# Front by token pairs, other PSUM banks for x and y, and a new written-out order in a four-stage hybrid kernel on eight cores

## The chip, the cores and the metric

One Trainium2 chip, all 8 cores, each with one sequence of a batch of eight; no core talks to another. The metric is the device time of the slowest core in microseconds (us). A core has five engines with queues of their own: PE (TensorE, matrix products and transposes into PSUM), DVE (VectorE), ACT (ScalarE), POOL (GpSimd), and SP, which here starts the transfers. They meet only through semaphores. The kernel uses eight PSUM banks of 512 float32 columns: three named G, two H, one DN, two S.

## What is computed

Per core, x is 512 tokens by 256. The reference, cut:

```python
x = x + attn_a(layernorm(x))     # s = ln W_spin + b; scores = (s W_J) s^T / 16, softmax, times s;
                                 # tanh(beta * (s + mean(s) W_global + local field))
x = x + ffn(layernorm(x))        # fp4 quantise-dequantise (blocks of 16) of x, weights and h;
                                 # silu(gate) * up, 704 wide, then down to 256
x = x + attn_b(layernorm(x))     # delta = mean over features of softplus(x W_delta + b);
                                 # h_t = exp(delta A) h + delta (x B), 16 states, scan over tokens;
                                 # y = h C + D x
x = x + ffn(layernorm(x))        # the same weights again
```

## The kernel before, in words

Tokens are four tiles t of 128. Everything is loaded once at the start, and the output tiles are stored at the end. The work is cut into small helper functions, one per step, and each engine's queue is a written-out list of calls, such as `a_sT(2)`, `f_gu(13)`. The list is the order on that engine. Every helper first waits on semaphores and at its end raises one, so the list order and the waits together decide the timing. Prefixes: `a_` attention, `w_` quantising and transposing the weights, `x_` normalising and quantising the input of a feed-forward (n = 0 to 3 the first, 4 to 7 the second), `f_` feed-forward, `s_` state space.

- *Front.* After warm-up products (`stay_warm`, L1549) TensorE transposes the normalised tiles in two token pairs: `a_lnT(p)` (L1333) writes both feature halves of pair p into one bank S[p], and ScalarE copies it whole (L502). `a_sT(i)` on TensorE (L1349) projects one half o of one pair p into H[o]; ScalarE's `a_sT(o)` (L507) copies a whole bank, so it needs both pairs. Everything behind (`a_eT`, `a_stok`, `a_gi`, `a_score`) waits for these copies.
- *Softmax.* `a_score(t)` fills S[t % 2]; VectorE takes the maximum (`a_nmax`), ScalarE the exponential (`a_exp`, L530), TensorE transposes (`a_probT`) and multiplies (`a_av`), VectorE mixes (`a_mix`), ScalarE takes the tanh. `tables(name)` switches ScalarE's function table if another is loaded; in `a_exp` it is called behind the wait for `a_nmax`.
- *Weights.* `w_max`, `w_s1`, `w_inv`, `w_y` and `w_shift` on VectorE, `w_code` and `w_copy` on ScalarE, `w_q` on GpSimd (one product over a whole piece, L320), `w_T` on TensorE.
- *Feed-forward.* `x_max` to `x_shift` quantise a tile, `x_q` scales it on GpSimd, `x_T` (L1434) transposes it in S[0] and `x_T`/`x_lo` split it into a high and a low part. `f_gu(3n + j)` is one third of the gate and up products of tile n, in bank G[j]. `f_silu`, `f_h`, `f_max`, `f_s1`, `f_inv`, `f_y`, `f_code`, `f_shift` and `f_q` make the quantised h; `f_hT` and `f_lo` transpose and split it in banks H, `f_down` multiplies, `f_add` adds to x.
- *State space.* `s_lnT` and `s_z` use bank S[1]; `s_bx`, `s_mean` and `s_y` use S[0], the bank of `x_T`. VectorE copies `delta` (L1029), ScalarE makes `dA` from it, VectorE `dBx`, the scan and the add (`s_add`). In the order before, these pieces stand among the products of the second feed-forward.

## Time and profile before

| what | value |
|---|---|
| time, median of 3 runs | 114.92 us (114.84 to 114.95) |
| profiled execution, its own time | 115.15 us |
| its span, slowest core (core 2) | 113.4 us; cores 111.9 to 113.4 |
| busy of TensorE, VectorE, ScalarE, GpSimd | 104.7, 91.8, 69.0, 61.8 us |
| granted TensorE clock, mean of a core | 0.998 to 1.000 |
| transfers | 4.02 MB read in the first 17 us, 0.52 MB written at the end |

Times within the profile count from the first instruction of the core. Each row of the timeline gives the start and the length of a run of like instructions, and in brackets the idle time in front of it with what ended that. A product's end is modelled, so it reaches a little past the start of the next.

### The profile page before, as it was taken

To read this page: it belongs to the slowest core of one execution; us is meant where nothing else is said; L and a number is where in the kernel's file an instruction comes from. 1 tells how busy PE (TensorE), PEld (TensorE's weight loads), DVE (VectorE), ACT (ScalarE), POOL (GpSimd) and SP (SyncE) were. 2 spreads that over 40 slices of the span, in tenths; PEclk is the share of its full clock that TensorE was granted. 3 is DMA by queue.
4 is the path that set the end of the run, shared out by engine and by line. 5 is a ranking of instruction groups with operands and counts; after the bars stand their busy time and mean duration, and the time that the engine had idled before them with its cause. 6 is when DMAs were issued, how large, how long until landed. Compare 5 with 4: busy or idle time off the path is not lost.

```text
span 113.4 us, 1974 instructions; the slowest of 8 cores (111.9 to 113.4 us)
## 1 busy us (share of the span) xinstructions
PE 104.7 (92%) x584; PEld 83.2 (73%) x584; DVE 91.8 (81%) x281; ACT 69.0 (61%) x159; POOL 61.8 (54%) x102
## 2 busy tenths in 40 slices
PE   4997889999999879999999999979999999999990
PEld 2366577556888568788889888955786877799990
DVE  0537996577689999999999849897899999989741
ACT  4024546858797767447864876757978753684410
POOL 4230006468645242679697686877063479798600
PEclk9999999999999999999999999999999999999999
DMA  3999950000000000000000000000000000000031
GB/s 99 194 284 318 313 209 0 0 0 6 0 3 3 0 0 0 0 0 6 3 0 0 0 0 6 3 0 0 0 0 0 6 0 0 3 0 34 15 98 46
DMA packets 2459, 4.67 MB, mean 41 GB/s; under 512 B 400, under 2 KB 912, under 8 KB 2448
## 3 DMA queue, kind: packets, MB, share of 16 engines
q1 hardware_dynamic: 2448, 4.54, 13.2%
q8 instruction: 5, 0.08, 0.3%
q14 instruction: 6, 0.05, 0.1%
HBM read 4.02 MB, written 0.52 MB: 40 GB/s over the span
## 4 chain that ended last, share of the span: by engine, by line
PE 56%; DVE 24%; ACT 9%; issue 5%; POOL 4%; POOLq 0%; DVEq 0%; ACTq 0%
PE gu_ps L1463 13%; PE side_ps L1389 6%; PE dn_ps L1496 6%; PE gu_ps L1550 6%; PE side_ps L1346 6%; PE side_ps L1496 4%; PE h_ps L1477 3%; PE h_ps L1346 3%; DVE h L981 2%; ACT L483 2%; DVE hmax L988 2%; PE side_ps L1545 2%; PE dn_ps L1409 2%; DVE wgu_lo L959 1%; ACT sT L512 1%
## 5 line engine op out<-in xcount | busy, mean ns | idle before, releaser
L1463 PE MATMUL gu_ps<-wgu_hi,xT_hi 128*128 128x512 f32 (+1 forms) x48 | 15.8, 411 | 1.2 <-DVE xT_lo L963 1.2
L326 POOL TENSOR_TENSOR wst<-wk,wscale 128x1024 f32<-128x1024 bf16 (+2 forms) x5 | 9.5, 1914 | 13.2 <-DVE wk L829 13.2
L364 POOL TENSOR_TENSOR hq<-hk,hs 128x512 f32<-128x512 bf16 (+1 forms) x16 | 12.6, 792 | 5.8 <-DVE hk L829 5.5
L1463 PE MATMUL gu_ps<-wgu_hi,xT_lo 128*128 128x512 f32 (+1 forms) x48 | 14.2, 377 | 0.0
L1463 PE MATMUL gu_ps<-wgu_lo,xT_hi 128*128 128x512 f32 (+1 forms) x48 | 14.2, 376 | 0.0
L338 POOL TENSOR_TENSOR h<-h,hinv 128x512 f32<-128x512 f32 (+1 forms) x16 | 12.3, 789 | 2.2 <-DVE hinv L1005 2.2
L353 POOL TENSOR_TENSOR xq<-xk,xs 128x256 f32<-128x256 bf16 x8 | 5.3, 663 | 13.1 <-DVE xk L829 13.1
L587 ACT ACTIVATE silu<-gu_ps 128x256 f32<-128x256 f32 (+1 forms) x24 | 8.6, 364 | 6.2 <-PE gu_ps L1463 6.1
L1496 PE MATMUL dn_ps<-wd_hi,hT_hi 128*128 128x256 f32 x36 | 10.9, 304 | 0.2 <-DVE hT_lo L970 0.2
L603 ACT ACTIVATE hT_hi<-h_ps 128x512 fp32r<-128x512 f32 (+1 forms) x16 | 7.6, 485 | 5.1 <-PE h_ps L1477 5.0
L1463 PEld LDWEIGHTS gu_ps<-wgu_hi,xT_hi 128*128 128x128 f32 x48 | 7.9, 188 | 3.4 <-DVE xT_lo L963 2.0
L595 ACT ACTIVATE hk<-h 128x512 uint16<-128x512 uint16 (+1 forms) x16 | 7.3, 490 | 4.6 <-POOL h L338 4.6
L1463 PEld LDWEIGHTS gu_ps<-wgu_hi,xT_lo 128*128 128x128 f32 x48 | 8.9, 188 | 1.5
L1463 PEld LDWEIGHTS gu_ps<-wgu_lo,xT_hi 128*128 128x128 f32 x48 | 8.9, 188 | 1.4
L1496 PE MATMUL dn_ps<-wd_hi,hT_lo 128*128 128x256 f32 x36 | 9.8, 279 | 0.0
L970 DVE SCALAR_TENSOR_TENSOR hT_lo<-h_ps,hT_hi 128x512 fp32r<-128x512 f32 (+1 forms) x16 | 8.3, 536 | 1.2 <-ACT hT_hi L603 1.0
L981 DVE SCALAR_TENSOR_TENSOR h<-silu,gu_ps 128x256 f32<-128x256 f32 (+1 forms) x24 | 9.0, 384 | 0.3 <-ACT silu L587 0.2
L988 DVE TENSOR_REDUCE hmax<-h 128x16 f32<-128x256 f32 (+1 forms) x24 | 8.7, 384 | 0.2
L1496 PE MATMUL dn_ps<-wd_lo,hT_hi 128*128 128x256 f32 x30 | 8.4, 279 | 0.0
L483 ACT ACT_TABLE_LOAD x6 | 7.7, 1283 | 0.8 <-PEq L1719 0.7
L1550 PE MATMUL gu_ps<-ident 128*128 128x512 f32 (+1 forms) x10 | 6.8, 859 | 1.5 <-POOL ident L383 1.5
L1409 PE MATMUL dn_ps<-stok,probT 128*128 128x256 f32 x32 | 7.8, 386 | 0.3 <-DVE sg L898 0.3
(134 smaller groups left out, 275.2 us busy)
## 6 DMA issues: line engine op xcount, KB each, us to landing
wst<-in_w_gate_up_dram SPq DMA_DIRECT2D x2, 512.0 KB, 6.8
wst<-in_w_down_dram SPq DMA_DIRECT2D x2, 352.0 KB, 9.6
X<-in_x_dram SPq DMA_DIRECT2D x2, 256.0 KB, 3.3
out_dram<-X SPq DMA_DIRECT2D x4, 128.0 KB, 1.9
wst<-in_w_gate_up_dram SPq DMA_DIRECT2D x1, 384.0 KB, 8.6
params<-in_small_dram SPq DMA_DIRECT2D x1, 272.0 KB, 9.7
wspT<-in_w_spin_t_dram SPq DMA_DIRECT2D x1, 256.0 KB, 5.1
wjT<-in_w_j_t_dram SPq DMA_DIRECT2D x1, 256.0 KB, 6.5
```

Of the source, the lines that this page charges most:

```text
L326: last = nc.gpsimd.tensor_tensor(blocks(wst[k][:, 0:n]), blocks(wk[k][:, 0:n].bitcast(BF16)), per_block(wscale[:, k, 0:nb], nb), ALU.mult)
L338: nc.gpsimd.tensor_tensor(blocks(h[:, s, at]), blocks(h[:, s, at]), per_block(hinv[:, s, b0:b1], b1 - b0), ALU.mult).then_inc(f_y_done, 1)
L364: last = nc.gpsimd.tensor_tensor(blocks(hq[:, s, at]), blocks(hk[:, s, at].bitcast(BF16)), per_block(hs1[:, s, b0:b1], b1 - b0), ALU.mult)
L483: nc.scalar.preload_act_table_set(name)
L587: nc.scalar.activation(silu[:, n % DEPTH, at], G[j][:, 0:at.stop - at.start], ACT.Silu).then_inc(f_silu_done, 1)
L981: nc.vector.scalar_tensor_tensor(h[:, s, at], silu[:, s, at], DOWN_V, G[j][:, width:2 * width], ALU.mult, ALU.mult).then_inc(f_h_done, 1)
L988: nc.vector.tensor_reduce(hmax[:, s, at.start // BLK:at.stop // BLK], blocks(h[:, s, at]), AX_X, ALU.max, apply_absolute_value=True).then_ ...
L1346: last = nc.tensor.matmul(to, weights[:, c, o * P:(o + 1) * P], src[:, c], start=(c == 0), stop=(c == C - 1))
L1409: last = nc.tensor.matmul(DN[:, 0:D], probT[:, t % 2, m], stok[:, m], start=(m == 0), stop=(m == T - 1))
L1463: last = nc.tensor.matmul(gu_ps[:, to], left[:, n % DEPTH, c], right[:, c, to], start=(k == 0 and c == 0), stop=(k == 2 and c == C - 1))
L1496: last = nc.tensor.matmul(down_bank(n)[:, 0:D], left[:, n % DEPTH, c], right[:, c], start=(c == 0 and k == 0), stop=(c == FULL and k == 1))
L1550: nc.tensor.matmul(G[0][:, 0:columns], ident[:], ident[:, 0:1].to_broadcast([P, columns]), start=True, stop=True)
```

## The change

The front goes by token pairs: each feature half of a pair's transposes gets a bank of its own (`LN = [S, G]`), ScalarE copies one half and VectorE the other; the projection of pair p goes to H[p] and is copied per pair and half, with a sum per pair that VectorE adds (`a_sum`). `a_eT` and `a_stok` wait only for their pair. In the second feed-forward, tiles 4 to 6 are transposed in H[0], and the state-space output y goes to H[1], one matrix product at a time. `delta` is copied by ScalarE. GpSimd's `w_q` is two products, `a_sg` four. All five lists are in a new order; cut to its core:

```diff
+        LN = [S, G]
...
+        def x_bank(n):
+
+            return H[0] if T <= n < LAST else S[0]
```

GpSimd's `w_q` and `a_sg`:

```diff
-                last = nc.gpsimd.tensor_tensor(blocks(wst[k][:, 0:n]), blocks(wk[k][:, 0:n].bitcast(BF16)),
-                                               per_block(wscale[:, k, 0:nb], nb), ALU.mult)
+                for half in range(2):
+                    b0, b1 = half * nb // 2, (half + 1) * nb // 2
+                    at = slice(b0 * BLK, b1 * BLK)
+                    last = nc.gpsimd.tensor_tensor(blocks(wst[k][:, at]), blocks(wk[k][:, at].bitcast(BF16)),
+                                                   per_block(wscale[:, k, b0:b1], b1 - b0), ALU.mult)
...
-            def a_sg():
+            def a_sg(t):
+                pool.wait_ge(a_stok_done, t // 2 + 1)
                 pool.wait_ge(a_gi_done, 1)
...
+                nc.gpsimd.tensor_tensor(sg[:, t], stok[:, t], gi[:], ALU.add).then_inc(a_sg_done, 1)
```

ScalarE's copies, and its list at the start, before the scores and at the end of the state-space part:

```diff
             def a_lnT(p):
...
+                act.wait_ge(a_lnT_ready, C * p + 1)
+                nc.scalar.activation(lnT[:, 0, p * PT:(p + 1) * PT], LN[p][0][:, 0:PT], ACT.Copy).then_inc(a_lnT_done, 1)
+
+            def a_sT(i):
+                p, o = divmod(i, C)
+                if i == 0:
                     act.wait_ge(small_loaded, 16)
...
+                act.wait_ge(a_sT_ready, C * p + C)
+                nc.scalar.activation(sT[:, o, p * PT:(p + 1) * PT], H[p][:, o * PT:(o + 1) * PT], ACT.Identity,
+                                     bias=bsp[:, o:o + 1], accum_out=sum_pair[:, p, o:o + 1]).then_inc(a_sT_done, 1)
...
+            def s_delta(t):
+                act.wait_ge(s_bx_ready, t + 1)
+                act.wait_ge(s_delta_ready, t + 1)
+                nc.scalar.activation(delta[:, t], S[0][0:NS, P:2 * P], ACT.Copy).then_inc(s_delta_done, 1)
...
             tables(EXP_LN)
+            tables(TANH_SILU)
             a_norm(0)
+            a_norm(2)
             a_lnT(0)
-            a_norm(2)
             a_lnT(1)
             a_sT(0)
             a_sT(1)
+            a_sT(2)
+            a_sT(3)
+            a_eT(0)
             w_code(0)
-            a_eT(0)
+            a_eT(1)
+            a_exp(0)
             a_stok(0)
+            a_gi()
+            w_code(1)
+            w_code(2)
+            w_copy(0)
             a_stok(1)
...
             a_exp(1)
...
+            s_delta(3)
+            s_dA(3)
             x_code(5)
             f_silu(12)
             x_T(5)
...
-            s_dA(3)
```

VectorE's new functions and its list at the start (its `s_delta` goes):

```diff
+            def a_lnT(p):
+                dve.wait_ge(a_lnT_ready, C * p + 2)
+                nc.vector.tensor_copy(lnT[:, 1, p * PT:(p + 1) * PT], LN[p][1][:, 0:PT]).then_inc(a_lnT2_done, 1)
+
+            def a_sum():
+                dve.wait_ge(a_sT_done, C * PAIRS)
+                nc.vector.tensor_tensor(sumT[:], sum_pair[:, 0], sum_pair[:, 1], ALU.add).then_inc(a_sum_done, 1)
...
+            a_bias(0)
             a_norm(1)
+            a_bias(1)
             a_norm(3)
-            a_bias(1)
+            a_lnT(0)
+            a_lnT(1)
             w_max(0)
```

TensorE's waits in `a_eT` (and in the same way `a_stok`), `s_bx` and `s_y`:

```diff
-                pe.wait_ge(a_sT_done, C)
+                pe.wait_ge(a_sT_done, C * h + C)
...
-                if t == 1:
-                    pe.wait_ge(s_done, 1)
+                if t >= 1:
+                    pe.wait_ge(s_dBx_done, t)
...
-                nc.tensor.matmul(S[0][:, D:2 * D], hs[:, t], cT, start=True, stop=True).then_inc(s_y_ready, 1)
+                if t == 0:
+                    pe.wait_ge(f_lo_done, 2 * T)
+                else:
+                    pe.wait_ge(s_done, t)
+                nc.tensor.matmul(H[1][:, 0:D], hs[:, t], cT, start=True, stop=True).then_inc(s_y_ready, 1)
```

TensorE's new list, front and middle: `a_lnT(0)`, `a_lnT(1)`, `a_sT(0..3)`, `a_eT(0)`, `a_eT(1)`, `a_score(0)`, `a_gi`, `a_stok(0)`, `a_stok(1)`, `a_score(1)`, `w_T(0)`, `w_T(1)`, `a_probT(0)`, `a_score(2)`, `a_score(3)`, `a_probT(1)`, `a_av(0)`, ...; later `f_down(6)`, `s_lnT(2)`, `f_down(7)`, `s_z(4)`, `s_z(5)`, `s_y(0)`, `s_bx(1)`, `s_mean(1)`, `s_lnT(3)`, `s_bx(2)`, `s_mean(2)`, `s_z(6)`, `s_z(7)`, `s_y(1)`, `s_y(2)`, `s_bx(3)`, `x_T(4)`, `s_mean(3)`, `f_gu(12)`, `f_gu(13)`, `s_y(3)`, `x_T(5)`, ... Before, the middle read `s_z(4)`, `s_z(5)`, `s_y(1)`, `s_lnT(3)`, `x_T(4)`, `s_z(6)`, `s_z(7)`, `s_bx(2)`, `s_mean(2)`, `f_gu(12)`, `s_y(2)`, `f_gu(13)`, `x_T(5)`, `f_gu(14)`, `s_bx(3)`, `s_mean(3)`, `f_gu(15)`, `s_y(3)`, ...

VectorE's new list around y: `s_add(0)`, `x_stats(4)`, `x_aggr(4)`, `s_norm(3)`, `s_dBx(1)`, `s_sp(2)`, `x2_norm(0)`, `x_max(4)`, `s_scan(1)`, `x_s1(4)`, `x_inv(4)`, `s_dBx(2)`, `x_y(4)`, `s_scan(2)`, `s_add(1)`, `x_shift(4)`, `x_stats(5)`, `x_aggr(5)`, `s_add(2)`, `x_stats(6)`, `s_sp(3)`, `x_lo(4)`, ... GpSimd's around the last `w_q` of the front: `x_veps(0)`, `x_rstd(0)`, `w_q(3)`, `x_q(0)`.

## Rows read from the trace of the kernel before

**Rows 1.** The page, busy time, share of the span and instructions per engine.
```profile
PE 104.7 (92%) x584; PEld 83.2 (73%) x584; DVE 91.8 (81%) x281; ACT 69.0 (61%) x159; POOL 61.8 (54%) x102
```

**Rows 2.** Busy time by stretch: PE, PEld, DVE, ACT, POOL, clock, DMA.
```profile
45.00:57.00 12.00, 12.00 (x64) 9.93 (x63) 11.61 (x41) 7.56 (x22) 8.52 (x12) 1.00 0.01 2
...
80.00:90.00 10.00, 9.95 (x51) 7.32 (x48) 9.25 (x33) 8.41 (x17) 3.55 (x7) 1.00 0.01 2
```

**Rows 3.** Timeline of TensorE, front: start, length, line, out, in, count.
```profile
8.13 0.60 PE L1340 MATMUL side_ps<-ident,lnA 128*128 128x128 f32 x4
...
10.82 2.84 PE L1346 MATMUL h_ps<-lnT,wspT 128*128 128x256 f32 x12
14.54 0.66 PE L1371 MATMUL gu_ps<-ident,sT 128*128 128x128 f32 x4 [0.87 <-ACT sT L512]
15.03 3.62 PE L1346 MATMUL side_ps<-sT,wjT 128*128 128x256 f32 x16
...
18.92 1.88 PE L1389 MATMUL side_ps<-sT,eT 128*128 128x512 f32 x4
...
29.26 1.04 PE L1421 MATMUL gu_ps<-ident,wst 128*128 128x128 f32 x8
...
40.41 0.73 PE L1463 MATMUL gu_ps<-wgu_hi,xT_hi 128*128 128x512 f32 x2 [0.93 <-DVE xT_lo L963]
```

**Rows 4.** Timeline of ScalarE, front.
```profile
9.27 0.59 ACT L493 ACTIVATE lnA<-X,bias_a,rstd_a 128x256 f32<-128x256 f32 x1
...
13.49 0.19 ACT L512 ACTIVATION_READ_ACCUMULATOR sT<-h_ps,params 128x1 f32 x1
...
22.65 0.84 ACT L559 ACTIVATE wk<-wst 128x768 uint16<-128x768 uint16 x1
...
29.89 1.08 ACT L564 ACTIVATE wgu_hi<-gu_ps 128x512 fp32r<-128x512 f32 x2 [0.66 <-PE gu_ps L1421]
31.00 1.28 ACT L483 ACT_TABLE_LOAD   x1
32.29 0.91 ACT L549 ACTIVATE sg<-sg,params 128x256 f32<-128x256 f32 x2
```

**Rows 5.** Timeline of VectorE, the operation that releases f_gu(0).
```profile
39.94 0.42 DVE L963 SCALAR_TENSOR_TENSOR xT_lo<-side_ps,xT_hi 128x256 fp32r<-128x256 f32 x1
```

**Rows 6.** Groups by shape: busy us, mean ns of one, idle before.
```profile
L886 DVE TENSOR_REDUCE nmax<-side_ps 128x1 f32<-128x512 f32 x4 | 2.7, 674 | 3.6 <-PE side_ps L1389 3.6
...
L646 ACT ACTIVATE dA<-delta,negA 16x128 f32<-16x128 f32 x4 | 1.6, 397 | 1.3 <-DVE delta L1032 1.3
...
L1032 DVE COPY delta<-side_ps 16x128 f32<-16x128 f32 x4 | 1.1, 270 | 0.1
```

**Rows 7.** Timeline of TensorE from the state-space middle to the end.
```profile
74.53 1.16 PE L1346 MATMUL side_ps<-lnTS,wdlT 128*128 128x128 f32 x8
76.59 0.70 PE L1545 MATMUL side_ps<-params,hs 128*128 128x256 f32 x2 [0.91 <-DVE hs L1047]
...
80.31 0.73 PE L1463 MATMUL gu_ps<-wgu_hi,xT_hi 128*128 128x512 f32 x2
...
85.22 0.60 PE L1531 MATMUL side_ps<-lnTS,params 128*16 128x128 f32 x4
...
96.51 0.73 PE L1463 MATMUL gu_ps<-wgu_hi,xT_hi 128*128 128x512 f32 x2 [0.28 <-DVE xT_lo L963]
...
110.34 0.28 PE L1496 MATMUL side_ps<-wd_hi,hT_lo 128*128 128x256 f32 x1
```

**Rows 8.** Timeline of ScalarE, the load in front of dA(3).
```profile
85.64 1.28 ACT L483 ACT_TABLE_LOAD   x1
```

**Rows 9.** Timeline of GpSimd and VectorE, products and a shift beside one.
```profile
25.98 3.42 POOL L326 TENSOR_TENSOR wst<-wk,wscale 128x1024 f32<-128x1024 bf16 x2 [1.47 <-DVE wk L829]
...
57.29 1.53 POOL L338 TENSOR_TENSOR h<-h,hinv 128x512 f32<-128x512 f32 x2
...
58.40 0.49 DVE L829 TENSOR_SCALAR hk<-hk 128x192 uint16<-128x192 uint16 x1
```

More of the change, by code:

```diff
@@ L395, in _ @@
             w_q(0)
-            a_sg()
+            a_sg(0)
             w_q(1)
+            a_sg(1)
             w_q(2)
-            w_q(3)
+            a_sg(2)
+            a_sg(3)
             x_veps(0)
             x_rstd(0)
+            w_q(3)
+            x_q(0)
             x_veps(1)
             x_rstd(1)
-            x_q(0)
-            x_q(1)
             x_veps(2)
             x_rstd(2)
+            x_q(1)
             x_veps(3)
@@ L423, in _ @@
             f_q(4)
+            f_q(5)
             s_veps(0)
@@ L655, in _ @@
             a_sT(1)
+            a_sT(2)
+            a_sT(3)
+            a_eT(0)
             w_code(0)
-            a_eT(0)
+            a_eT(1)
+            a_exp(0)
             a_stok(0)
+            a_gi()
+            w_code(1)
+            w_code(2)
+            w_copy(0)
             a_stok(1)
-            a_eT(1)
-            s_expA()
-            w_code(1)
-            a_gi()
-            a_exp(0)
-            w_code(2)
             a_exp(1)
             a_probT(0)
-            a_probT(1)
+            w_copy(1)
+            s_expA()
             w_code(3)
             a_exp(2)
+            a_probT(1)
             a_exp(3)
-            w_copy(0)
-            w_copy(1)
             a_tanh(0)
-            a_tanh(1)
             a_probT(2)
@@ L1108, in _ @@
-            x_aggr(1)
             w_lo(3)
             x_max(0)
+            a_add(1)
             x_s1(0)
+            a_mix(2)
+            x_inv(0)
+            x_y(0)
+            x_stats(1)
+            a_add(2)
+            x_shift(0)
+            w_lo(4)
+            x_aggr(1)
+            x_stats(2)
+            a_mix(3)
+            x_aggr(2)
+            w_lo(5)
             x_bias(1)
-            x_inv(0)
-            a_mix(2)
-            x_y(0)
+            x_lo(0)
+            a_add(3)
@@ L1154, in _ @@
-            x_lo(2)
-            s_negA()
-            f_s1(0)
-            x_shift(3)
-            f_inv(0)
+            x_max(3)
+            f_s1(0)
+            f_inv(0)
+            w_lo(7)
+            x_lo(2)
+            f_h(3)
+            x_s1(3)
+            f_max(3)
+            x_inv(3)
             f_h(4)
             f_h(5)
-            f_max(3)
+            f_shift(0)
+            x_y(3)
             f_max(4)
@@ L1561, in _ @@
             a_lnT(0)
+            a_lnT(1)
             a_sT(0)
-            a_lnT(1)
             a_sT(1)
@@ L1566, in _ @@
             a_sT(3)
-            a_stok(0)
             a_eT(0)
             a_eT(1)
-            a_stok(1)
             a_score(0)
             a_gi()
+            a_stok(0)
+            a_stok(1)
             a_score(1)
-            a_score(2)
-            a_probT(0)
-            a_probT(1)
-            a_score(3)
-            a_av(0)
             w_T(0)
             w_T(1)
-            a_av(1)
+            a_probT(0)
+            a_score(2)
+            a_score(3)
+            a_probT(1)
+            a_av(0)
             a_probT(2)
             a_probT(3)
+            a_av(1)
             w_T(2)
@@ L1592, in _ @@
             f_gu(0)
+            f_gu(1)
+            w_T(7)
             x_T(1)
-            f_gu(1)
             f_gu(2)
             f_gu(3)
+            x_T(2)
             f_gu(4)
-            x_T(2)
             f_gu(5)
-            w_T(7)
+            w_T(8)
             f_gu(6)
             f_gu(7)
+            f_hT(0)
             x_T(3)
             f_gu(8)
-            w_T(8)
-            f_hT(0)
+            w_T(9)
             f_gu(9)
             f_hT(1)
-            w_T(9)
             f_gu(10)
@@ L1619, in _ @@
             f_down(3)
+            f_hT(5)
             s_z(0)
             s_z(1)
+            s_bx(0)
             f_down(4)
-            s_bx(0)
-            f_hT(5)
+            f_down(5)
+            s_lnT(1)
             f_hT(6)
+            f_hT(7)
+            s_z(2)
+            s_z(3)
             s_mean(0)
-            s_lnT(1)
-            f_down(5)
-            s_z(2)
-            f_hT(7)
-            s_z(3)
+            f_down(6)
+            s_lnT(2)
+            f_down(7)
+            s_z(4)
+            s_z(5)
             s_y(0)
-            f_down(6)
-            f_down(7)
-            s_lnT(2)
             s_bx(1)
             s_mean(1)
-            s_z(4)
-            s_z(5)
-            s_y(1)
             s_lnT(3)
-            x_T(4)
+            s_bx(2)
+            s_mean(2)
             s_z(6)
             s_z(7)
-            s_bx(2)
-            s_mean(2)
+            s_y(1)
+            s_y(2)
+            s_bx(3)
+            x_T(4)
+            s_mean(3)
             f_gu(12)
-            s_y(2)
             f_gu(13)
+            s_y(3)
             x_T(5)
             f_gu(14)
-            s_bx(3)
-            s_mean(3)
             f_gu(15)
-            s_y(3)
+            x_T(6)
             f_gu(16)
-            x_T(6)
             f_gu(17)
```

390 lines of the change are left out of this document (185 added, 205 removed).

## The prediction

> **What bounds the kernel now.** I read the page's share per engine first: TensorE holds 92% of the span, VectorE 81%, the others about half [rows 1]. The split into stretches comes next, because an average hides where two engines are full together: from 45 to 57 us TensorE is busy for 12.00 of 12.00 and VectorE for 11.61 [rows 2]. There neither can be hurried by the other, so a lead gained before is carried through, and none is gained. The gain must come from places where TensorE's queue waits. So I went through its timeline and marked waits and work that is done early or late. The first region is the front, up to the first gate/up product f_gu(0) at 40.41 [rows 3]; the second is the state-space middle, up to f_gu(12) at 80.31 and on to 96.51 [rows 7]. After 96.51 TensorE runs nearly unbroken to its last product at 110.34 [rows 7].
>
> **Step 1, the front by pairs.** Now ScalarE makes its second normalise a_norm(2) only at 9.27, after the first copy [rows 4], so a_lnT(1) is late; and both a_sT copies wait for the last projection, after which TensorE waits 0.87 us before a_stok(0) at 14.54 [rows 3]. In the new order a_norm(2) stands right behind a_norm(0) and its a_bias(1) moves ahead of VectorE's second norm, so all four normalised blocks exist before the warm-up lets a_lnT(0) start at 8.13 [rows 3]. From there by hand:
> - eight transposes at 0.13 (1.04 for eight [rows 3]): 8.13 to 9.2. Each pair's copy is now two halves of 256 columns, ScalarE and VectorE side by side. ScalarE's lies between 0.40 (16x128 [rows 6]) and 0.54 (512 columns: two in 1.08 [rows 4]); VectorE's between 0.27 (128 columns [rows 6]) and 0.42 (256 from PSUM [rows 5]). I take 0.40 for both, the ends nearest in width; the first pair's are hidden by a_lnT(1). At the outer ends this moves the stage by 0.2.
> - sixteen projection passes at 0.24 (2.84 for twelve [rows 3]): 9.2 to 13.1.
> - a_eT(0), eight passes at 0.225 (3.62 for sixteen [rows 3]): it needs only pair 0, whose two copies end near 12.5, so 13.1 to 14.9. Pair 1's copies, about 0.4 and a 0.19 accumulator read each [rows 4], end at 14.3 and are hidden by it. a_eT(1): to 16.7. a_score(0) starts at 16.7, against 18.92 [rows 3]. By 18.92 the kernel before has also done both a_stok (eight transposes, about 0.9), which still come here. Lead: 2.2 - 0.9 = 1.3, and 1.5 if the transposes are hidden in part; I take 1.4.
>
> **Step 2, a table load takes half of it back.** The new ScalarE list loads the tanh table after the exp table at the start, so the first a_exp must load the exp table again, and in a_exp that load stands behind the wait for a_nmax(0). a_score(0) ends at 18.4, a_nmax(0) takes 0.67 [rows 6] to 19.1, the load 1.28 [rows 4] to 20.4, the exponential with its read 0.8 to 21.2. Behind it on ScalarE are a_stok(0), a_gi, w_code(1), w_code(2), w_copy(0), a_stok(1) and only then a_exp(1): 0.5 + 0.3 + 1.0 + 0.8 (768 columns in 0.84 [rows 4]) + 0.5 + 0.5 is 3.6, each counted without the 0.1 by which neighbours overlap. So a_exp(1) ends at 25.5. TensorE's list up to a_score(3), which needs it (a_gi, both a_stok, a_score(1), w_T(0), w_T(1), a_probT(0), a_score(2)), ends at 24.9. It waits 0.6 to 0.7, and the lead is 0.8 from there. Without a load on this path the wait vanishes; with more than one load's length it grows one for one.
> The row has no drain: the copies ahead of the load at 31.00 end at 30.97 and the next ACTIVATE starts at 32.29 [rows 4]. The Trainium skill (ScalarE: Activation LUTs, "What ACT_TABLE_LOAD costs") adds a drain of some 1.4 us to each switch; by it the lead here would be about -0.6, by the row 0.8. This trace does not agree, so the sum goes by the row.
>
> **Step 3, to f_gu(0) and through the full stage.** The tanh, residual, statistics and quantising of x(0) come in the same sequence, and VectorE stays full. Its xT_lo at 39.94 [rows 5] releases f_gu(0) at 40.41; walked through the new lists, this comes at 39.5: a lead of 0.9, which the full stage carries. The GpSimd edits cost nothing here. A whole w_q pair of 1024 and 768 columns took 3.42 together, and halves of 512 take at most 1.06 [rows 9], so a split adds about 0.15, five times 0.75; the latest, w_q(3), ends near 35.2, and x_q(0) behind it is not wanted before 37.1. That 1.9 is its cover; without it x_q(0) and f_gu(0) go late one for one. a_sg in four parts is hidden in the same way by the waits for a_mix.
> What halves may return: VectorE's 192-column shift at 58.40 took 0.49 and ended with the GpSimd product that ran from 57.29 to 58.82 [rows 9]. The Trainium skill (SBUF — State Buffer, "Who interferes with whom") states that such a pair excludes one another for a whole instruction; the row bears it out. The worth is below 0.3 for a few shifts, in the range and not in the sum.
>
> **Step 4, the middle.** Now s_bx(1) waits for s_add(0), s_bx(2) and s_bx(3) for x_lo(4) and x_lo(5), because x transposes, B-products, means and y all use S[0]. TensorE waits 0.91 for scan 1 at 76.59 [rows 7]. The pieces of token tiles 2 and 3 lie between products of the second feed-forward. In the new lists x transposes use H[0] and y uses H[1]; s_bx(t) waits only for s_dBx(t-1), and ScalarE copies delta. The copy costs 0.28 to 0.40 there against 0.27 on VectorE [rows 6]: four times at most 0.13 more on one chain, and four times 0.2 less on VectorE's queue. I take 0.38, like the dA of the same shape. H[1] is single: s_y(t) waits for s_add(t-1), and s_y(1), s_y(2) stand almost together on TensorE. What is queued behind s_y(2) is s_bx(3), x_T(4), s_mean(3), f_gu(12).
> Walking the lists: s_z(4) and s_z(5) now end at 75.7 [rows 7] with s_bx(1) and s_mean(1) done (1.1). The new list puts those two behind s_y(0) (0.6), so s_y(0) ends at 75.7 - 0.9 - 1.1 less a little, 73.5, and the two at 74.6. s_lnT(3) waits for VectorE, which has s_add(0), statistics and norm of 0.4 each in front: 0.4, to 75.2. s_bx(2), s_mean(2), s_z(6), s_z(7): 2.2, to 77.4; s_y(1) to 78.0. s_y(2) waits for s_add(1), and that for scan 2: s_mean(2) at 76.3, delta and dA 0.8, product, x_y(4) and scan 1.1, the add 0.4, which is 78.6: 0.65. s_y(2), s_bx(3), x_T(4): to 80.0. s_mean(3) waits for s_sp(3): from 77.4 seven ScalarE steps of 0.33 and one VectorE add, 80.4: 0.4. With the mean it is 81.0. These 1.5 of waits take the place of those now from 75.7 to 80.3. f_gu(12) starts at 81.0, later than 80.31, but s_bx(3), s_mean(3) and s_y(2) are already done: 0.6, 0.6 and 0.7 with their drains [rows 7], 1.7 from start to start. So the lead is still 80.3 + 1.7 - 81.0 = 1.0.
>
> **Step 5, the tail.** From f_gu(12) to the last product TensorE now takes 110.34 + 0.28 - 80.31 = 30.3 [rows 7]. Less the 1.7, it is 28.6. Also the transposes before 96.51 end early and f_gu(21) waits for xT_lo(7): 0.28 by the row [rows 7], about 0.4 with the drain of the transposes in front. That chain hangs on scan 3, whose dA stood behind the table load at 85.64 [rows 8]; the new list makes dA(3) before any silu of the second feed-forward, so that from there on one switch of tables is left of three. I give 0.4 back: 28.2. The end is 81.0 + 28.2 = 109.2 against 110.6.
>
> **Sum.** 1.4 of step 1, -0.6 of step 2, +0.1 between there and f_gu(0), +0.1 in the middle, +0.4 in the tail: 1.4. The profiled execution took 115.15 with a span of 113.4, 0.23 above the median shown; I take the difference from the median: 114.92 - 1.4 = 113.5.
>
> **Rivals.**
> - More: ScalarE's other work hides the table load, and the middle's waits halve (-0.8). Then the lead is 2.1 to 2.6: 112.6. For it: the 1.5 of waits is a sum of three estimates. Against: the load stands behind the wait for a_nmax(0).
> - Part only: the front holds but the middle gives it back. f_gu(12) at 81.6 and none of the tail's 0.4: 81.6 + 28.6 = 110.2, 114.5. For it: VectorE is full to 9.25 of 10 us in 80 to 90 [rows 2].
> - Same: a table switch on the path of a_exp(1) costs one load length more than the row, by a drain ahead of it. Front lead -0.5, then +0.5 from middle and tail: 114.9. Against: the row of the load at 31.00, with nothing between it and its neighbours [rows 4]. The Trainium skill (ScalarE: Activation LUTs, "What ACT_TABLE_LOAD costs") is what states such a drain.
> - Slower: the single bank H[1]. Place: s_y(2) on TensorE, s_add(1) on VectorE. Four TensorE steps in a row (s_y(1), s_y(2), s_mean(3), f_gu(12)) each wait for VectorE's one queue. If its operations in front come 0.5 later each, f_gu(12) starts at 83.0, and with the tail's 28.2 the end is 111.2: +0.6, 115.5. It decides from f_gu(12) at 82.4 on (82.4 + 28.2 = 110.6). For it: VectorE's fullness, and that nothing of the feed-forward is left between those steps as cover. Against: delta leaves VectorE.
>
> **Chances.** Forecast 0.50 (own range 113.0 to 114.1), more 0.10, part only 0.14, same 0.08, slower 0.18. About 0.2% (0.23 us) is what a measurement of this kernel can tell from no change. Faster: 0.50 + 0.10 + part only 0.11 = 0.71; same: 0.08 + 0.03 = 0.11; slower 0.18. The bounds of the single costs (copies 0.2, load 0 to twice 1.28, waits 0.7 to 3.0) reach beyond both outer cases only if all go one way. Range 112.4 to 115.3: it cuts about half of slower and a part of more, under 2 in 10.
>
> **What would show it.** Step 1: a_score(0) near 16.7 and no wait before a_eT(0). Step 2: a load of 1.28 between a_nmax(0) and a_exp(0), and a wait of TensorE before a_score(3). Step 3: f_gu(0) near 39.5. Step 4: f_gu(12) near 81.0, waits before s_lnT(3), s_y(2), s_mean(3) of about 0.5 each. Step 5: no wait before f_gu(21); two table loads fewer after 80 and two more before 25. The prediction is wrong if f_gu(0) starts after 40.4, or f_gu(12) after 82.4.

## The result and the profile after

The changed kernel takes 125.22 us (median of four runs, 124.88 to 125.32) where the kernel before takes 114.94 beside it: a ratio of 1.0899, with an interval of 1.0878 to 1.0921. The forecast was 113.5, faster; the result is far above its range. The ratios here leave disturbed runs out where a kernel has others; in the changed kernel every run had disturbed cores, so its ratio is of those.

The first view to read is the span and the mean granted clock of each core of the changed kernel.

```profile
core 0: 113.5 us, clock 1.000
core 1: 113.7 us, clock 0.999
core 2: 113.0 us, clock 1.000
core 3: 113.2 us, clock 0.997
core 4: 122.7 us, clock 0.830
core 5: 122.8 us, clock 0.831
core 6: 123.0 us, clock 0.831
core 7: 122.5 us, clock 0.832
```

There are two results in one execution. Four cores had a lower clock and ended near 123; the time is that of the slowest. The other four kept the clock, and they too show no gain: 113.0 to 113.7, where the kernel before has 111.9 to 113.4. In the other runs other cores fell, always both of a pair (0 and 1, 2 and 3, and so on). I call a pair fallen when its mean clock in an execution is below 0.9; here 15 of 20 pairs fell, in five executions.

The stretches of a fallen core, core 4 (busy time of PE, PEld, DVE, ACT, POOL with counts, then the granted clock, DMA share and GB/s):

```profile
12.00:13.00 1.00, 1.00 (x6) 0.89 (x5) 1.00 (x2) 0.79 (x3) 0.00 (x0) 1.00 0.87 289
13.00:14.00 1.00, 1.00 (x6) 0.85 (x5) 1.00 (x2) 0.23 (x2) 0.00 (x0) 0.82 1.08 344
14.00:20.00 6.00, 6.00 (x24) 4.24 (x23) 4.54 (x12) 3.13 (x4) 2.07 (x2) 0.81 0.32 111
20.00:60.00 40.00, 38.75 (x174) 30.78 (x172) 34.11 (x104) 27.67 (x64) 21.98 (x34) 0.81 0.00 1
60.00:100.00 40.00, 38.59 (x225) 32.62 (x224) 32.70 (x103) 23.97 (x67) 22.46 (x43) 0.81 0.00 1
```

The same stretches of core 0, which kept the clock:

```profile
13.00:14.00 1.00, 1.00 (x6) 0.90 (x5) 1.00 (x2) 0.56 (x4) 0.00 (x0) 1.00 1.01 320
14.00:20.00 6.00, 6.00 (x28) 4.28 (x27) 5.74 (x16) 3.71 (x5) 2.07 (x2) 1.00 0.41 144
```

The clock falls at 13 us, in the front, and stays at 0.81 to the end. This is neither of the two levels, 1.2 and 2.4 GHz (0.50 and 1.00 in these columns), but between them. What it costs differs by product. The four products of the first score, with 512 columns each, fill TensorE on both cores; from their start to the next start it is 2.10 us on core 4 and 1.71 on core 0, a factor of 1.23:

```profile
15.98 2.27 PE L1413 MATMUL side_ps<-sT,eT 128*128 128x512 f32 x4
18.08 1.23 PE L1402 MATMUL h_ps<-wglT,sumT 128*128 128x256 f32 x4
```

The gate and up products, which take most of the time, lose less: with 512 columns one follows the other after 0.26 us on core 4 and after 0.23 on core 0, a factor of 1.13. From the start of a_lnT(0) to the last product it is 112.2 to 112.6 us on cores 4 to 7 and 102.4 to 103.1 on cores 0 to 3: that is the 9 to 10 us by which the fallen cores end later.

The Trainium skill (TensorE: Matmul & The Clock Gate, "Seeing it yourself") describes a limit on peak current that puts a whole die at 13/16 of the clock when several of its cores multiply densely, and that depends on the data. 13/16 is 0.8125, which agrees with the rows. That the whole die falls does not agree: above, cores 4 to 7 fell together, but in the third execution cores 2 and 3 fell while 0 and 1 of the same die stayed at 1.00.

Now the core that kept the clock, read against the prediction's steps. TensorE's front on core 0 (start, length, line, out, in, count, idle before):

```profile
7.32 0.63 PE L1363 MATMUL side_ps<-ident,lnA 128*128 128x128 f32 x4 [0.17 <-ACT lnA L504]
8.39 0.66 PE L1363 MATMUL gu_ps<-ident,lnA 128*128 128x128 f32 x4 [0.44 <-ACT lnA L504]
8.88 3.62 PE L1368 MATMUL h_ps<-lnT,wspT 128*128 128x256 f32 x16
12.34 3.62 PE L1368 MATMUL side_ps<-sT,wjT 128*128 128x256 f32 x16
15.79 1.88 PE L1413 MATMUL side_ps<-sT,eT 128*128 128x512 f32 x4
17.50 1.03 PE L1402 MATMUL h_ps<-wglT,sumT 128*128 128x256 f32 x4
...
24.63 1.98 PE L1413 MATMUL side_ps<-sT,eT 128*128 128x512 f32 x4 [0.48 <-ACT prob L546]
...
39.35 0.74 PE L1494 MATMUL gu_ps<-wgu_hi,xT_hi 128*128 128x512 f32 x2 [0.97 <-DVE xT_lo L992]
```

ScalarE beside it; the load stands between nmax and the exponential, as forecast, and nothing lies between its end and the next start:

```profile
18.42 1.28 ACT L494 ACT_TABLE_LOAD   x1 [1.83 <-DVE nmax L916]
19.71 0.69 ACT L546 ACTIVATE prob<-side_ps,nmax 128x512 f32<-128x512 f32 x1
```

The middle and the tail on TensorE, core 0:

```profile
73.78 0.61 PE L1565 MATMUL side_ps<-lnTS,params 128*16 128x128 f32 x4
...
75.41 0.44 PE L1545 MATMUL side_ps<-ident,sn 128*128 128x128 f32 x2 [0.58 <-DVE sn L833]
...
79.06 0.67 PE L1583 MATMUL h_ps<-params,hs 128*128 128x256 f32 x2 [0.71 <-DVE X L1076]
...
81.10 0.61 PE L1574 MATMUL side_ps<-zabs,mean_w 128*16 128x128 f32 x4 [0.46 <-DVE zabs L1056]
81.64 0.72 PE L1494 MATMUL gu_ps<-wgu_hi,xT_hi 128*128 128x512 f32 x2
...
95.07 0.71 PE L1494 MATMUL gu_ps<-wgu_hi,xT_hi 128*128 128x512 f32 x2
...
98.78 0.63 PE L1512 MATMUL h_ps<-ident,hq 128*128 128x128 f32 x4 [0.49 <-DVE hT_lo L999]
```

f_gu(21) at 95.07 no longer waits. But f_hT(10) at 98.78 does, which it did not before. The reason stands in VectorE's list and GpSimd's list at that time, core 0, one fence each:

```profile
96.14 0.50 DVE L859 TENSOR_SCALAR hk<-hk 128x512 uint16<-128x512 uint16 x2
96.56 1.07 DVE L1027 TENSOR_SCALAR hs<-hmax 128x44 f32<-128x44 f32 x1
...
100.46 1.07 DVE L1027 TENSOR_SCALAR hs<-hmax 128x32 f32<-128x32 f32 x1
```

```profile
96.53 1.05 POOL L372 TENSOR_TENSOR hq<-hk,hs 128x512 f32<-128x512 bf16 x1
...
100.44 1.05 POOL L372 TENSOR_TENSOR hq<-hk,hs 128x512 f32<-128x512 bf16 x1
```

f_s1 works on 44 and 32 columns and takes 1.07, twice, over the length of a GpSimd product (1.05) that one of the shifts ahead of it had released. In both cases the product had started first, by 0.02 to 0.03. In the kernel before, f_s1(6) started 0.04 ahead of that product and took 0.18 (core 2, VectorE and GpSimd):

```profile
97.88 0.18 DVE L998 TENSOR_SCALAR hs<-hmax 128x44 f32<-128x44 f32 x1
```

```profile
97.92 1.06 POOL L364 TENSOR_TENSOR hq<-hk,hs 128x512 f32<-128x512 bf16 x1 [0.69 <-DVE hk L829]
```

f_s1(6) has not moved in the list: in both kernels it stands right behind f_shift(10) and f_shift(11). What changed is GpSimd's side. Before, it had been idle for 0.69 and waited for the shift; now it comes straight from the product ahead, at 96.53, just before f_s1. f_s1(7) did get a new neighbour: f_shift(13) now stands between it and f_shift(12). In the kernel before it started 0.19 ahead of its product and took 0.27.

Cores start up to 1 us apart, so I compare distances from the start of a_lnT(0), on cores that kept the clock (before: 8.13 and the starts in [rows 3, 7]):

```
from a_lnT(0) to       before  forecast  changed (cores 0 to 3)
a_score(0)              10.79    8.57     8.14 to 8.47
f_gu(0)                 32.28   31.37    31.5 to 32.0
f_gu(12)                72.18   72.87    73.7 to 74.3
last product           102.21  100.8    102.4 to 103.1
```

### The profile page after: what moved, and what is told of

It reads as the page before. It is cut to its first block, busy times and chain, and to the rows that moved or that the text cites. A ratio compares the mean times of both kernels' runs of the same rounds, so it can differ in the third digit from the quotient of the medians.

```text
span 123.0 us, 2003 instructions; the slowest of 8 cores (113.0 to 123.0 us)
## 1 busy us (share of the span) xinstructions
PE 115.6 (94%) x584; PEld 94.8 (77%) x584; DVE 93.2 (76%) x280; ACT 69.9 (57%) x167; POOL 62.2 (51%) x110
## 4 chain that ended last, share of the span: by engine, by line
PE 87%; DVE 5%; DMA 3%; issue 1%; POOL 1%; ACT 0%; SPq 0%; DVEq 0%
PE gu_ps L1494 29%; PE dn_ps L1531 11%; PE side_ps L1368 7%; PE dn_ps L1433 7%; PE side_ps L1413 7%; PE h_ps L1512 5%; PE side_ps L1531 4%; DMA X<-in_x_dram 3%; PE h_ps L1368 3%; PE gu_ps L1448 2%; PE h_ps L1583 2%; PE h_ps L1423 2%; PE side_ps L1574 2%; PE side_ps L1458 1%; DVE X L1076 1%
## 5 line engine op out<-in xcount | busy, mean ns | idle before, releaser
L1494 PE MATMUL gu_ps<-wgu_hi,xT_hi 128*128 128x512 f32 (+1 forms) x48 | 17.0, 441 | 1.2 <-DVE xT_lo L992 1.2
L1494 PE MATMUL gu_ps<-wgu_hi,xT_lo 128*128 128x512 f32 (+1 forms) x48 | 15.6, 411 | 0.0
L1494 PE MATMUL gu_ps<-wgu_lo,xT_hi 128*128 128x512 f32 (+1 forms) x48 | 15.6, 411 | 0.0
L335 POOL TENSOR_TENSOR wst<-wk,wscale 128x512 f32<-128x512 bf16 (+2 forms) x10 | 9.0, 918 | 10.3 <-DVE wk L859 10.3
L1494 PEld LDWEIGHTS gu_ps<-wgu_lo,xT_hi 128*128 128x128 f32 x48 | 10.3, 219 | 1.4
L1494 PEld LDWEIGHTS gu_ps<-wgu_hi,xT_lo 128*128 128x128 f32 x48 | 10.3, 219 | 1.4
L1494 PEld LDWEIGHTS gu_ps<-wgu_hi,xT_hi 128*128 128x128 f32 x48 | 9.1, 220 | 2.6 <-DVE xT_lo L992 1.8
L1433 PE MATMUL dn_ps<-stok,probT 128*128 128x256 f32 x32 | 9.1, 437 | 0.0
L1413 PE MATMUL side_ps<-sT,eT 128*128 128x512 f32 x16 | 8.9, 699 | 0.0
L1512 PE MATMUL h_ps<-ident,hq 128*128 128x128 f32 x48 | 8.4, 305 | 0.0
```

Of the source, the lines that this page charges most:

```text
L335: last = nc.gpsimd.tensor_tensor(blocks(wst[k][:, at]), blocks(wk[k][:, at].bitcast(BF16)), per_block(wscale[:, k, b0:b1], b1 - b0), ALU.mult)
L1413: last = nc.tensor.matmul(S[t % 2], eT[:, c, t * P:(t + 1) * P], sT[:, c], start=(c == 0), stop=(c == C - 1))
L1433: last = nc.tensor.matmul(DN[:, 0:D], probT[:, t % 2, m], stok[:, m], start=(m == 0), stop=(m == T - 1))
L1494: last = nc.tensor.matmul(gu_ps[:, to], left[:, n % DEPTH, c], right[:, c, to], start=(k == 0 and c == 0), stop=(k == 2 and c == C - 1))
L1512: last = nc.tensor.transpose(H[j][:, (c - c0) * P:(c - c0 + 1) * P], hq[:, n % DEPTH, c * P:(c + 1) * P], ident[:])
```

## The experiments

They ran on five chips; the times of the kernel before on the same chip stand beside each. Two questions are kept apart: how many pairs fall, and what cores that keep the clock do. For each run the expectation stands first; the results of a chip follow together behind its runs, in the same order.

**Second chip: the pause.** Before, TensorE stops for 0.87 us at 13.7 [rows 3]; in the new order it does not. Theory P: that stop keeps the clock up. The first run puts it back, all of the first eT behind all four copies:

```diff
-                pe.wait_ge(a_sT_done, C * h + C)
+                pe.wait_ge(a_sT_done, C * PAIRS)
```

> The changed kernel, with one wait changed: a_eT(0) waits for all four a_sT copies, as in the kernel before, so that TensorE pauses about 1.2 us between the projections and a_eT. Theory P (the front without a pause on TensorE is what lowers the granted clock): clock 1.0 on all cores, spans 113.3 to 114.7, time 115.0 to 116.2. Rival Q (the clock falls for another cause in the changed kernel, such as the fuller other engines or the denser stages behind): 0.81 to 0.84 on one die or both, time near 125 as without the edit.

The second fills the stop in the kernel before with two products of the identity by a constant:

```diff
             a_sT(3)
+            stay_warm(BANK)
+            stay_warm(BANK)
             a_stok(0)
```

> The kernel before, with its pause on TensorE behind the four projections filled by two warm-up products of 512 columns (1.72 us of work whose result nobody reads). Nothing else is changed. Theory P: the clock falls to 0.81 to 0.84 on at least one pair of cores soon after, and the time goes to 122 to 126. Rival Q: clock 1.0, time 114.8 to 115.3.

The third is the first with f_s1 ahead of the shift that releases the GpSimd product:

```diff
+            f_s1(6)
             f_shift(10)
             f_shift(11)
-            f_s1(6)
...
+            f_s1(7)
             f_shift(12)
             f_shift(13)
-            f_s1(7)
```

> e1_pause, and in VectorE's tail f_s1(6) moves ahead of f_shift(10) and f_s1(7) ahead of f_shift(12). Theory L (these two small tensor_scalar operations take 1.07 instead of 0.17 us because each is held by a GpSimd product that a shift has just released): both go back to about 0.2, f_hT(10) and what follows come earlier, and the span falls by 1.0 to 1.8 against e1_pause on cores at full clock. Rival: the tail is bound elsewhere, and the span falls by less than 0.3.

The fourth is the first without `tables(TANH_SILU)` at the start.

> e1_pause without the early load of the tanh table, so that a_exp(0) needs no load of its own. Theory (the load of 1.28 on the path of the first exponential holds a_score(3)): the load and the wait before a_score(3) vanish, f_gu(0) comes 0.3 to 0.8 earlier, and the span falls by 0.2 to 0.8 against e1_pause on cores at full clock. Rival: hidden by the pause or given back behind, under 0.2.

Before took 116.97 here, and on this chip half of its pairs have a mean clock near 0.975 in every run. The four took 118.67 (ratio 1.013, 1.0031 to 1.0228), 117.51 (1.006, 1.0027 to 1.0094), 117.12 (0.9999, 0.9976 to 1.0023) and 119.21 (1.0151, 0.9895 to 1.0407). Fallen pairs: 0 of 20, 0 of 48, 0 of 40, 2 of 16. The first two are above what was expected without a fall, as on this chip the kernel before is slower too. The pause seemed to hold the clock, but the changed kernel itself had not run on this chip, and filling the pause of the kernel before brought no fall.

The two side questions were settled on cores that kept the clock. With f_s1 moved, from f_gu(12) to the last product it is 27.7 in place of 28.8; the median span falls by 0.95, from 114.65 to 113.7, just short of the 1.0 expected. Without the load, f_gu(0) comes 1.5 sooner behind a_lnT(0) (31.58 on core 2, against 33.08 on core 4 of the first run) and the span falls by 1.45: more than was expected of either.

And the clock showed another form, here core 0 of the first run:

```profile
18.00:21.00 3.00, 3.00 (x16) 2.29 (x15) 2.71 (x6) 1.28 (x2) 1.68 (x2) 0.86 0.00 0
21.00:33.00 12.00, 12.00 (x48) 7.77 (x47) 9.37 (x22) 10.86 (x22) 7.22 (x8) 0.81 0.01 2
33.00:36.00 3.00, 3.00 (x19) 2.67 (x18) 2.07 (x8) 1.06 (x3) 1.32 (x3) 0.95 0.00 0
36.00:100.00 64.00, 60.61 (x361) 50.04 (x360) 59.86 (x194) 42.52 (x113) 40.73 (x72) 1.00 0.01 1
```

Here 0.81 ends after some 15 us, under a full TensorE. Such a dip lies behind the means of 0.975. The second run, the kernel before with its pause filled, has one too, on cores 0 to 3 from 23 to 38 us. The pairs counted as fallen on the next chips have means of 0.83 to 0.84, like the cores above whose clock stays down.

**Third chip: the changed kernel again, and what fills the pause.**

> The changed kernel itself, on the same chip as the three beside it. Theory P (TensorE's unbroken run of real products at the front brings the granted clock down): on at least one pair of cores the clock falls to 0.81 near 13 us and stays there to the end, spans of these cores near 122.8, whole time 124 to 126. Rival Q (the fall belongs to the chip or to that execution, not to the order of the front): on this chip the clock dips for some 15 us between 18 and 39 us as it did in the kernel before and in the kernel with the pause put back, mean clock about 0.975 on the cores hit, whole time 116 to 119.

The next fills the pause of the kernel before with a real product, `matmul(G[0], wspT[:, c, 0:P], lnT[:, c])`, twice 512 columns, read by nobody.

> The kernel before with its pause of TensorE at 13 to 14 us filled by two 512-column products of real data (lnT by spatial weights, a result nobody reads), in place of the identity by a constant that left the clock as it was. Theory P: the clock falls at 13 to 15 us on some cores and stays down, those spans 119 to 122, whole time 120 to 126. Rival Q (the fall is no matter of that pause): 117 to 118.5, as with the identity product (117.5), and the dips stand where they stand in the kernel before.

Then the kernel with the pause, and the pause filled with `stay_warm(BANK)` and `stay_warm(BANK // 2)`.

> The changed kernel with the first product of eT held back as in the kernel with the pause, and the pause filled by the identity by a constant (768 columns, two passes each), so that TensorE does not stop but multiplies hardly any changing data. If it is the stop of TensorE that keeps the clock up, the clock falls near 13 us and stays at 0.81: 124 to 126. If it is what is multiplied, the clock does as in the kernel with the pause: dips of some 15 us, 118 to 119.5. Rival Q: as that too.

Last, the changed kernel with `WARM_UP = 1` in place of 3, and the f_s1 edit.

> The changed kernel with no pause put back, but two of the three full warm-up products taken away, so that TensorE stops from about 3.6 to 5.5 us, and with f_s1(6) and f_s1(7) ahead of the shifts they stood behind. Theory P with an account that runs from the start (less work ahead of 13 us leaves the clock up): no lasting fall, undisturbed cores' span 113.5 less 1.0 to 1.2 for the two f_s1, near 112.4, whole time 115 to 117 on a chip where the kernel before takes 116.9, about 1 us under it. If only the unbroken run from 8.5 us counts: the fall to 0.81 near 13 us is there, 123 to 125. If the missing warm-up costs TensorE its clock between 5.5 and 9 us, the transposes there show it, and the front starts up to 1 us later.

Before: 115.08, 0 of 52 pairs fallen. The changed kernel: 125.59 (ratio 1.0917, 1.0881 to 1.0953), 20 of 24. The filled kernel before: 115.67 (1.0057, 1.0037 to 1.0077), 0 of 40. The filled pause: 126.82, 9 of 24. The short warm-up: 126.01, 14 of 24. So the fall is no matter of one chip; a filled pause in the kernel before does not bring it, and less work ahead of 5 us does not stop it.

**Fourth chip: the run of products.** A control first, the changed kernel with only the f_s1 edit.

> The changed kernel with f_s1(6) and f_s1(7) issued ahead of the shifts they stood behind, nothing else; the control for the two beside it. Every theory of the clock: it falls to 0.81 between 13 and 15 us on some pairs and stays there, whole time 124 to 126. The theory of VectorE blocked behind GpSimd: on cores that keep the clock, f_s1 takes 0.2 to 0.35 in place of 1.07, the end comes 1.0 to 1.2 sooner than in the changed kernel, span 112.0 to 112.6 against 113.0 to 113.7. Its rival (the order of VectorE's list doesn't matter at the end): 113.0 to 113.7.

Then the transposes between the products, `a_stok(0), a_eT(0), a_stok(1), a_eT(1), a_score(0), a_gi()`.

> As the control, but the transposes of stok(0) and stok(1) stand ahead of eT(0) and eT(1), so that the run of 256-column products (sT, then eT) is broken twice by four transposes, without a stop and without added work. Theory R (an unbroken run of real products of more than some 4 us lowers the clock): no lasting fall, all spans 112 to 114, whole time 114 to 116, near the kernel before. Rival (a full TensorE at the front, whatever it does, or the other engines' work beside it): falls as in the control, 124 to 126.

The kernel before, filled with the real product and with both a_eT ahead of both a_stok:

> The kernel before with its pause filled by the real product as before, and eT(0), eT(1) moved ahead of stok(0), so that sT, the filling product and eT make one run of real products of some 8 us without transposes. Theory R: the clock now falls in the kernel before too, on some pairs between 13 and 16 us, those spans 119 to 123, whole time 121 to 126. Rival (the cause lies in what else was changed): 115.5 to 117 where the kernel before takes 115.0, all clocks 0.99 to 1.00.

And the third kernel of the second chip once more.

> The kernel with the pause and the two f_s1 moved, which ran on another chip, now beside the control on one chip. If the stop of TensorE keeps the clock up: no core stays at 0.81 to the end, spans 113 to 115.5, whole time 115.5 to 118. If the earlier result belonged to that chip: falls as in the control, 124 to 127.

Before: 115.05, 2 of 64 fallen, so here the kernel before falls now and then too. The control: 115.35 (1.0014, 0.9992 to 1.0036), 3 of 40; its cores that kept the clock have a median span of 112.2, as expected of the moved f_s1. Transposes between: 125.1, 4 of 16. The kernel before with the run: 115.7 (1.0054, 1.0035 to 1.0073), 0 of 28. The pause: 126.61, 7 of 16. Theory P falls with the core 0 of this last run, whose clock goes down inside the pause itself, at 13.3 us, while TensorE has nothing to do:

```profile
12.00:13.00 1.00, 0.31 (x2) 0.00 (x0) 1.00 (x2) 0.65 (x3) 0.00 (x0) 1.00 1.00 298
...
13.20:13.30 0.10, 0.00 (x0) 0.00 (x0) 0.10 (x1) 0.10 (x2) 0.00 (x0) 0.99 0.95 246
13.30:13.40 0.10, 0.00 (x0) 0.00 (x0) 0.10 (x1) 0.07 (x1) 0.00 (x0) 0.81 0.70 282
```

Theory R, the unbroken run, falls too: core 0 of the kernel before with the run is full from 12 us on, and stays at 1.00.

```profile
12.00:13.00 1.00, 1.00 (x6) 0.90 (x5) 1.00 (x2) 0.31 (x1) 0.00 (x0) 1.00 0.98 298
13.00:14.00 1.00, 1.00 (x5) 0.62 (x4) 0.97 (x2) 0.98 (x3) 0.00 (x0) 1.00 0.97 348
14.00:20.00 6.00, 6.00 (x29) 4.62 (x28) 5.44 (x12) 2.83 (x6) 1.34 (x1) 1.00 0.33 117
```

The control fell in 3 of 40, the changed kernel in 20 of 24 on another chip, and the two are the same up to 96 us: the chips differ much, and only shares on one chip can be compared.

**Fifth chip: other engines of the front, and the price of the table load.**

> The changed kernel with the two f_s1 moved, once more, as the reference for the three beside it on one chip. Its pairs of cores fell in 3 of 40 cases on one chip; the changed kernel, the same up to 96 us, in 20 of 24 on another. Cores that keep the clock: span 111.6 to 112.7, time 114.9 to 115.7 where nothing falls.

> As the control without the load of the tanh and SiLU tables at the start, so that the exponentials' tables are still there when a_exp(0) comes. Theory T (the second load makes ScalarE late by 1.28 at a_exp(0), and a_score(3) by 0.6 to 0.7): cores that keep the clock end 0.5 to 0.8 sooner, span near 111.5, time near 114.4. Rival (another wait takes its place): 112.2. On the clock: if early work of ScalarE raises the share of falls, it drops to that of the kernel before, under 1 pair in 20; if not, it is that of the control.

```diff
             tables(EXP_LN)
-            tables(TANH_SILU)
             a_norm(0)
```

> As the control, with w_max(1) ahead of w_inv(0) and w_y(0) in VectorE's list, as in the kernel before, so that VectorE waits some 1 us for the second load of weights near 11 us instead of working through from 10 to 15. Theory V (VectorE and TensorE both unbroken there bring the fall): pairs fall as seldom as in the kernel before. Rival (not VectorE): as often as in the control. Time of cores that keep the clock: as the control, plus at most 0.3.

> The kernel before with its TensorE filled in one run (as in the run that moved eT ahead of stok) and with VectorE's w_inv(0) and w_y(0) ahead of w_max(1), so that both work unbroken at 10 to 15 us. Theory V: pairs now fall, more than 1 in 8, and the time of such executions is 120 to 126. Rival: 0 to 1 pair in 28 falls, 115.4 to 116.2.

Before: 114.98, 0 of 44 fallen. Control: 124.75, 16 of 32. Without the load: 124.49 (1.0834, 1.0815 to 1.0853), 18 of 28. VectorE's gap: 124.66, 12 of 32. Both engines full in the kernel before: 116.04 (1.0104, 1.0074 to 1.0135), 0 of 24. Neither leaving out the load nor giving VectorE its gap back stops the fall, and both engines full in the kernel before do not bring it. On cores that kept the clock the second load cost more than the 0.5 to 0.8 that I had expected here: the median span is 112.2 with it and 111.1 without, against 112.7 of the kernel before. Core 2 without it, the end of the front on TensorE: a_score(3) follows a_score(2) without a wait (eight products from 22.53), and f_gu(0) stands 30.20 behind a_lnT(0), against 31.49 on core 2 of the control.

```profile
22.53 3.60 PE L1412 MATMUL side_ps<-sT,eT 128*128 128x512 f32 x8
...
38.10 0.74 PE L1493 MATMUL gu_ps<-wgu_hi,xT_hi 128*128 128x512 f32 x2 [0.98 <-DVE xT_lo L991]
```

What the load costs on ScalarE shows on core 2 of the control and, in the second fence, on core 2 of the run without it:

```profile
30.02 0.51 ACT L559 ACTIVATE sg<-sg,params 128x256 f32<-128x256 f32 x1
```

```profile
29.18 0.51 ACT L559 ACTIVATE sg<-sg,params 128x256 f32<-128x256 f32 x1
```

This is the first tanh. Behind a_lnT(0), which starts at 7.83 and 7.90, it stands at 22.19 with the load and 21.28 without: 0.9 later.

VectorE at the tail, core 2 of the control, with f_s1 in front of the shifts:

```profile
96.07 0.33 DVE L1027 TENSOR_SCALAR hs<-hmax 128x44 f32<-128x44 f32 x1
96.31 0.40 DVE L859 TENSOR_SCALAR hk<-hk 128x512 uint16<-128x512 uint16 x2
...
99.46 0.28 DVE L1027 TENSOR_SCALAR hs<-hmax 128x32 f32<-128x32 f32 x1
```

0.33 and 0.28 in place of 1.07 each, and f_hT(10) no longer waits: from f_gu(12) to the last product it is 27.69, against 28.8.

**Sixth chip: the order of TensorE's list.** First undone, and nothing else, in the version without the load. Then done in the kernel before; there a_eT(1) on ScalarE and w_inv(0), w_y(0) on VectorE move too, so it is not the order alone.

```diff
-            a_lnT(1)
             a_sT(0)
+            a_lnT(1)
             a_sT(1)
...
+            a_stok(0)
             a_eT(0)
             a_eT(1)
+            a_stok(1)
             a_score(0)
             a_gi()
-            a_stok(0)
-            a_stok(1)
             a_score(1)
```

> The changed kernel with the two f_s1 moved and without the second table load, and TensorE's list at the front (lnT to score(1)) in the order of the kernel before; all copies by pairs, banks and other lists stay as changed. Theory O (that order makes the clock fall): no pair stays down, every core's span 111 to 112.5, time 114.0 to 115.2, a ratio of 0.99 to 1.00 to the kernel before, the first version under it. Rival (the other engines' part of the front): 1 pair in 5 or more falls, as in the runs with the new order on two of three chips, median 124 to 125 wherever an execution has a fallen pair.

> The kernel before with TensorE's list at the front (lnT to score(1)) in the order of the changed kernel, ScalarE's eT(1) ahead of the two stok copies to match, and VectorE's w_inv(0), w_y(0) ahead of w_max(1); its banks, single copies and everything behind stay. Theory O: pairs fall, 1 in 8 or more, and such executions take 121 to 126. Rival: none of 20 or more pairs falls, 114.5 to 116.

Before: 115.05, 0 of 48 fallen. Order undone: 115.76 (1.0059, 1.0036 to 1.0082), 0 of 28. Order done: 117.3 (1.0161, 1.0127 to 1.0196), and 2 of 24 fell, to 0.835, in executions of 128.03 and 128.23. TensorE of the first, core 0, is as full at 12 to 14 us as that of the new order:

```profile
12.00:13.00 1.00, 1.00 (x9) 0.92 (x8) 1.00 (x1) 0.91 (x4) 0.00 (x0) 1.00 1.04 318
13.00:14.00 1.00, 1.00 (x6) 0.90 (x5) 1.00 (x2) 0.11 (x2) 0.00 (x0) 1.00 0.95 315
```

Both outcomes point to the order. They do not settle it: no kernel with the whole new front ran on this chip, two of 24 against none of 76 is few, and on the fourth chip the kernel before itself fell in 2 of 64. A stop of TensorE was also left in: ahead of its first projections it waits 0.69 for the copy of a_lnT(0) in the filled versions of the kernel before and 0.56 here (core 0), where the new order waits at most 0.49 in the changed kernel's trace. No run filled this stop; against it as the cause stands the last run, which waits 1.17 there and fell twice. Undoing the order is also not free: a_score(0) comes 9.46 behind a_lnT(0) in place of 8.15, f_gu(0) 32.04 in place of 30.20, so that most of the front's lead is gone. Why the order undone took 115.76 though its spans have the median of the kernel before, 112.7, I did not find; its slowest cores, at 113.0 to 114.4, set it. No version beat the kernel before beyond its interval.

## Why the prediction was wrong, by its steps

- **Sum (failed).** It subtracted leads from the median before, and with that took every duration from a trace at clock 1.00. No step and no rival had a term for the clock, and none gave a reason for leaving it out; the one trace of the kernel before, at 0.998 to 1.000, showed nothing of it. It is worth 9 to 10 us, seven times the forecast gain. On the third to the fifth chip 103 of 236 pairs fell in the nine kernels with the new front, 2 of 160 in the kernel before and 0 of 92 in its three filled versions. Lasting falls begin at 13 to 17 us in every trace that has one, before the middle and the tail of the change are reached. So that the new front makes the fall frequent is shown; what in it does so stays open. The missing pause of TensorE, its full queue from 10 us on, the missing transposes between the products, the second load, VectorE's run and the long warm-up are each excluded as the sole cause. Left are the order of TensorE's list, to which the sixth chip points, the copies by halves and pairs, and what several of these do together. The transfers of the start still run when the clock falls (DMA share 0.87 to 1.08 on core 4); they are the same in the kernel before, and no run moved them.
- **Step 1 (right in its end, with two misses that work against each other).** a_score(0) came 8.14 to 8.47 behind a_lnT(0), forecast 8.57, and nothing waits before a_eT(0). But the four normalised blocks were not always there: on core 0 both a_lnT wait for them, 0.17 and 0.44. And the sixteen projections took 3.46 from start to start, forecast 3.9, because I had divided the length of a row, whose end is modelled and reaches past the next start.
- **Step 2 (place right, size wrong).** The load stands where it was put, and a_score(3) waits 0.48, forecast 0.6 to 0.7. But the price at f_gu(0) is 1.29, the whole load, and not 0.6. I followed TensorE only. The chain from there to f_gu(0) also runs over ScalarE's tanh and x(0), and the first tanh is already 0.9 late. The price is shown by the run without the load, and so is that ScalarE is late; where the remaining 0.4 arise was not followed.
- **Step 3 (lead too large).** f_gu(0) came 0.3 to 0.8 sooner than before, forecast 0.9; the wait for xT_lo is still 0.97. That the best cores come near the 0.9 is partly luck: without the load the lead is 2.1 (32.28 against 30.20), where the sum had 1.5, and with it the load takes 1.3 in place of 0.6. The term "below 0.3" for VectorE beside GpSimd was for the gain of halves in this stage. It was not looked for at the tail, where it decided.
- **Step 4 (waits right, size low).** The three waits stand where they were forecast, 0.58, 0.71 and 0.46 against 0.4, 0.65 and 0.4. From f_gu(0) to f_gu(12) it took 42.2 to 42.3, forecast 41.5. On core 0 the waits make 0.3 of the difference. Another 0.4 was lost before them: s_y(0) ends, with s_bx(1) starting at 73.78, 34.43 behind f_gu(0), forecast 34.0. So the full stage did not carry the lead whole, and the "little" that the sum took off there had no row. Core 0 also passed the bound that I had set, 74.27 behind a_lnT(0), by 0.05.
- **Step 5 (failed).** f_gu(21) does not wait, and after 80 us one load is left of three. But from f_gu(12) to the last product it took 28.8, forecast 27.9. The cause is that both f_s1 now start behind a long GpSimd product and are held for its length. With them ahead of the shifts, 27.69. The Trainium skill (SBUF — State Buffer, "Who interferes with whom") says that of two such instructions the one issued first holds the pair of ports for its whole length; 1.07 beside a product of 1.05, and 0.18 when issued first, agree with it. I had weighed this rule and priced it for one side only.

With f_s1 moved and the second load left out, the cores that kept the clock ended at a median span of 111.1, 1.6 under the kernel before. So a gain of the forecast's size was in the change, though the forecast had counted the load in. As it stood, the load and the two f_s1 gave the gain back, and the clock took some 9 to 10 us on top. In no execution of that best version did all cores keep the clock, so its time without a fall was not measured.

## What to carry to other kernels

Look at the granted clock of every core before reading anything else: a faster front can cost far more by the clock than it gains, and one undisturbed profile of the kernel before says nothing about that. Where a small operation of VectorE follows the instruction that releases a long GpSimd product, put it in front: behind, a start that differs by less than 0.1 us decided here between 0.18 and 1.07. Follow a table load on ScalarE's own list to the next gate, and not only to the first wait of TensorE.
